# The closing of the first attention: who normalises the last softmax, who makes low parts, and what the output projection waits for

## What was changed

In the first attention alone, and in the weight splits of the mixture behind it:

- The low probabilities of step 14 are made by VectorE (after its four additions of that step), no longer by GpSimd. The normalisation and the low probabilities of step 15 go from GpSimd to VectorE too.
- GpSimd makes the last group's four low output weights directly behind its last step, and then all low parts of the router, gate and up weights (VectorE made those of router and gate); those of the down weights as before. One count, `w_lo`, replaces two.
- ScalarE makes six weight high parts behind the high outputs of step 14 (two ahead of them before), two behind the exponentials, and loads the table of the square root behind the last high probabilities.
- VectorE's order in the closing: the low outputs 2 and 3 stand behind the shift; the four additions, which had weight splits and a norm's statistics between them, stand around the transposition with only the low probabilities behind them.
- TensorE waits for the last group's output weights head by head, not for all four at once.
- GpSimd copies the third token tile behind the second down-weight split, not behind the seventh.

```diff
@@ -699,6 +699,10 @@
 
             return lay == 1 and isinstance(g, int) and (g, h) == (G - 1, 1)
 
+        def before_closing(lay, g, h):
+
+            return lay == 0 and isinstance(g, int) and (g, h) == (G - 1, 1)
+
         def att_mask(eng, lay, u, h):
             c = att[lay]
             if lay == 0:
@@ -890,10 +894,14 @@
                 if t % 2 == 0:
                     pe.wait_ge(*c("o_hi", 4 * u + t + 2))
                     pe.wait_ge(*c("o_lo", 4 * u + t + 2))
-                if t == 0 and h == 0:
+                heads_apart = isinstance(g, int) and g == G - 1
+                if t == 0 and h == 0 and not heads_apart:
                     pe.wait_ge(*c("wo_hi", 4 * g + 4))
                     pe.wait_ge(*c("wo_lo", 4 * g + 4))
                 for j in range(J):
+                    if t == 0 and h == 0 and heads_apart:
+                        pe.wait_ge(*c("wo_hi", 4 * g + j + 1))
+                        pe.wait_ge(*c("wo_lo", 4 * g + j + 1))
                     last = three(ps_b[t][:, :], o_hi[:, t, j, :], o_lo[:, t, j, :], wo_hi[:, j, :], wo_lo[:, j, :], j == 0, j == J - 1)
                 last.then_inc(c["y_done"], 1)
 
@@ -1052,15 +1060,17 @@
             last = 2 * G - 1
             for j in range(J):
                 wo_high(G - 1, j)
-            beside(0, -1)
+            if lay:
+                beside(0, -1)
             for n in range(4):
                 out_high(last - 1, n)
+            if lay == 0:
+                beside(0, -1)
             exponentials(last)
             beside(0, 0)
             probs_high(last)
-            beside(0, 1)
-            beside(0, 2)
-            beside(0, 3)
+            if lay == 0:
+                nc.scalar.preload_act_table_set("sqrt_and_others")
             for n in range(4):
                 out_high(last, n)
             ln_sd(act, lns[2 * lay + 1], 0)
@@ -1139,19 +1149,15 @@
                 if do_score:
                     att_normalise(pool, lay, us)
                 split((), (3,))
-                if do_score:
+                if do_score and not before_closing(lay, g, h):
                     att_probs_low(pool, lay, us)
 
             if lay:
                 pool.wait_ge(*c("mask_in", 16))
             att_steps(pool, step)
-            if lay == 0:
-                step(G, 0, False, False, True, False)
-                att_normalise(pool, lay, 2 * G - 1)
-                att_probs_low(pool, lay, 2 * G - 1)
-            else:
-                for j in range(J):
-                    wo_low(G - 1, j)
+            for j in range(J):
+                wo_low(G - 1, j)
+            if lay:
                 att_mask(pool, lay, 2 * G - 1, 1)
 
         def att_dve(dve, lay, beside):
@@ -1324,6 +1330,8 @@
                 if do_score:
                     turn_probs(us)
                 end(3)
+                if before_closing(lay, g, h):
+                    att_probs_low(dve, lay, us)
 
             if lay:
                 dve.wait_ge(*c("qk_in", 16))
@@ -1336,16 +1344,15 @@
 
             last, ln = 2 * G - 1, lns[2 * lay + 1]
             added = lambda i: c("y_added", 2 * (G - 1) * PAIRS + i + 1)
-            if lay == 0:
-                beside(0, -2)
             turn_scores(last, 1)
             if lay:
                 scale_scores(last)
             out_low(last - 1, 0)
             out_low(last - 1, 1)
             maxima(last)
-            out_low(last - 1, 2)
-            out_low(last - 1, 3)
+            if lay:
+                out_low(last - 1, 2)
+                out_low(last - 1, 3)
             att_shift(dve, lay, last)
             if lay:
                 add_output(last - 1, 0, 0)
@@ -1361,18 +1368,16 @@
                 ln_stat(dve, ln, 0, added)
                 ln_stat(dve, ln, 1, added)
             else:
-                beside(0, -1)
+                out_low(last - 1, 2)
+                out_low(last - 1, 3)
                 sums(last)
-                beside(0, 0)
+                att_normalise(dve, lay, last)
                 add_output(last - 1, 0, 0)
                 turn_probs(last)
-                add_output(last - 1, 0, 1)
-                beside(0, 1)
+                for t in range(1, PAIRS):
+                    add_output(last - 1, 0, t)
+                att_probs_low(dve, lay, last)
                 ln_stat(dve, ln, 0, added)
-                add_output(last - 1, 0, 2)
-                beside(0, 2)
-                add_output(last - 1, 0, 3)
-                beside(0, 3)
                 ln_stat(dve, ln, 1, added)
             out_low(last, 0)
             out_low(last, 1)
@@ -1402,18 +1407,17 @@
             sp.dma_start(r_raw[:, :, :], router_t).then_inc(c["r_in"], 16)
             sp.dma_start(u_raw[:, :, :], up_t).then_inc(c["u_in"], 16)
             sp.wait_ge(c["w_hi"], 1 + 2 * FT)
-            sp.wait_ge(c["w_lo_pool"], FT)
+            sp.wait_ge(c["w_lo"], 1 + 2 * FT)
             sp.dma_start(d_raw[:, :, :], down_t).then_inc(c["d_in"], 16)
             sp.wait_ge(c["w_hi"], len(splits))
-            sp.wait_ge(c["w_lo_pool"], 2 * FT)
+            sp.wait_ge(c["w_lo"], len(splits))
             sp.wait_ge(c["logits"], 2)
             att_load_wq(sp, 1, 0)
 
 
 
         splits = [("r", 0)] + [(w, n) for w in "gud" for n in range(FT)]
-        SPLITS = {(0, -1): (0, 1), (0, 0): (2, 3), (0, 1): (4,), (0, 2): (5,), (0, 3): (6, 7),
-                  (1, 0): (8,), (1, 1): (9, 10), (1, 2): (11, 12), (1, 3): (13, 14)}
+        SPLITS = {(0, -1): (0, 1, 2, 3, 4, 5), (0, 0): (6, 7), (1, 0): (8,), (1, 1): (9, 10), (1, 2): (11, 12), (1, 3): (13, 14)}
 
         def split_parts(m):
 
@@ -1439,10 +1443,10 @@
             raw, hi, lo = split_parts(m)
             nc.scalar.activation(hi, raw, ACT.Copy).then_inc(moe["w_hi"], 1)
 
-        def split_low(eng, m, done):
-            eng.wait_ge(moe["w_hi"], m + 1)
+        def split_low(pool, m):
+            pool.wait_ge(moe["w_hi"], m + 1)
             raw, hi, lo = split_parts(m)
-            eng.tensor_tensor(lo, raw, hi.bitcast(F32), ALU.subtract).then_inc(moe[done], 1)
+            nc.gpsimd.tensor_tensor(lo, raw, hi.bitcast(F32), ALU.subtract).then_inc(moe["w_lo"], 1)
 
         def moe_beside_pe(h, t):
             pass
@@ -1452,9 +1456,7 @@
                 split_high(nc.scalar, m)
 
         def moe_beside_dve(h, t):
-            for m in SPLITS.get((h, t), ()):
-                if splits[m][0] in "rg":
-                    split_low(nc.vector, m, "w_lo")
+            pass
 
         def gated_values(i):
 
@@ -1522,8 +1524,7 @@
             pe.wait_ge(c["w_lo"], 1)
             logits(0)
             pe.wait_ge(*att[0]("y_added", 2 * G * PAIRS))
-            pe.wait_ge(c["w_lo"], 1 + FT)
-            pe.wait_ge(c["w_lo_pool"], FT)
+            pe.wait_ge(c["w_lo"], 1 + 2 * FT)
             up(0, 0, 0)
             ln_turn(pe, lns[1], PAIRS)
             ln_turn(pe, lns[1], PAIRS + 1)
@@ -1538,7 +1539,7 @@
             hidden_t(0)
 
             def finish():
-                pe.wait_ge(c["w_lo_pool"], 2 * FT)
+                pe.wait_ge(c["w_lo"], len(splits))
                 down(0, 0)
                 hidden_t(1)
 
@@ -1599,6 +1600,7 @@
                 hidden_hi(i - 1)
                 silu(i, 1)
 
+            act.wait_ge(c["w_lo"], 1 + FT)
             tokens(0, 0)
             ln_sd(act, lns[1], 1)
             logits(0)
@@ -1642,8 +1644,8 @@
 
         def moe_pool(pool):
             c = moe
-            for n in range(FT):
-                split_low(pool, 1 + FT + n, "w_lo_pool")
+            for m in range(1 + 2 * FT):
+                split_low(pool, m)
             pool.wait_ge(*att[0]("y_added", 2 * G * PAIRS))
             nc.gpsimd.memset(x_top[:, :, :], -1.0).then_inc(c["top_clear"], 1)
 
@@ -1672,8 +1674,9 @@
             tokens(0, 0)
             tokens(1, 1)
             for n in range(FT):
-                split_low(pool, 1 + 2 * FT + n, "w_lo_pool")
-            tokens(2, 0)
+                split_low(pool, 1 + 2 * FT + n)
+                if n == 1:
+                    tokens(2, 0)
             pool.wait_ge(c["x_w"], 1)
             tile(0, 0, False)
             tile(1, 1, False)
```

## The program it belongs to

```python
x = x + tanh(g_xattn[0]) * attention0(layernorm(x), ctx, Wq, Wk, Wv, Wo)   # 32 heads of 128, 8 key groups, masked
x = x + tanh(g_ffn[0])   * moe0(layernorm(x), gate_w, u, g, d)             # softmax router, top 2 of 16, silu(x g) * (x u)
x = x + tanh(g_xattn[1]) * attention1(layernorm(x), ctx, ...)              # with normed queries and keys
x = x + tanh(g_ffn[1])   * lora1(layernorm(x), A, B, Wr)                   # top 2 of 4

# attention0, the core:
scores = where(mask == 0, -1e9, q @ k.T / sqrt(128)); attn = softmax(scores); out = (attn @ v) @ Wo
```

## Where the time went without the edit

| what | value |
|---|---|
| time, median of 3 | 1282.54 us (1282.13 to 1285.5) |
| the profiled execution | 1283.73 us, its span 1281.9 us |
| TensorE matmul busy | 1210.1 us, 94% |
| VectorE busy | 851.5 us, 66% |
| GpSimd busy | 577.3 us, 45% |
| ScalarE busy | 428.2 us, 33% |
| mean granted TensorE clock | 0.978 |
| chain of waits that ended last, share of the span | TensorE 69%, VectorE 12%, GpSimd 7%, issue 6%, ScalarE 3% |

### Profiler output for the unedited kernel

One profiled execution on the slowest core, in us unless ns is written; L12 is line 12 of the kernel. 1 busy time (PEld: TensorE's weight loads), 2 busy tenths in 40 slices (PEclk: granted clock), 3 DMA queues, 4 the chain that ended last, 5 costly groups with the idle time before them and its releaser, 6 DMA issues.

```text
span 1281.9 us, 16859 instructions
## 1 busy us (share of the span) xinstructions
PE 1210.1 (94%) x6160; PEld 958.6 (75%) x6160; DVE 851.5 (66%) x1482; ACT 428.2 (33%) x732; POOL 577.3 (45%) x394
## 2 busy tenths in 40 slices
PE   7999999799999999999799999899999999999887
PEld 6887878587777777777587887577777777777665
DVE  4656635987888788888943125857666666667595
ACT  5144151222222223223342125444334444343422
POOL 4431432556757667565243112345455454554500
PEclk9999999899999999999899999899999999999996
DMA  7853830912222121212010003203122122211001
GB/s 263 271 152 112 256 121 8 315 57 74 74 81 74 47 76 65 82 42 99 1 58 33 1 0 129 83 9 107 42 74 74 49 70 77 74 41 42 33 1 66
DMA packets 57248, 106.73 MB, mean 83 GB/s; under 512 B 3504, under 2 KB 36272, under 8 KB 51824
## 3 DMA queue, kind: packets, MB, share of 16 engines
q1 hardware_dynamic: 56672, 105.04, 23.8%
q0 software_dynamic: 384, 1.05, 0.2%
q10 hardware_dynamic: 144, 0.00, 0.0%
HBM read 78.81 MB, written 27.26 MB: 83 GB/s over the span
## 4 chain that ended last, share of the span: by engine, by line
PE 69%; DVE 12%; POOL 7%; issue 6%; ACT 3%; DMA 1%; SPq 1%; POOLq 0%; ACTq 0%; DVEq 0%
PE ps_b L215 11%; PE ps_b L217 11%; PE ps_b L216 11%; PE ps_q L215 9%; PE ps_q L216 9%; PE ps_q L217 9%; PE ps_s L863 2%; PE ps_b L884 2%; DVE r_s L1192 2%; POOL qT L1084 2%; POOL wo_lo L1077 2%; PE ps_q L850 1%; POOL wq_lo L682 1%; DVE o_lo L1235 1%; PE ps_s L257 1%
## 5 line engine op out<-in xcount | busy, mean ns | idle before, releaser
L215 PE MATMUL ps_b<-wo_hi,o_hi 128*128 128x512 f32 x512 | 202.9, 396 | 14.6 <-POOL wo_lo L1077 11.5
L215 PE MATMUL ps_q<-hT_hi,wq_hi 128*128 128x512 f32 x512 | 207.5, 405 | 4.5 <-ACT qT L978 4.4
L217 PE MATMUL ps_b<-wo_hi,o_lo 128*128 128x512 f32 x512 | 201.3, 393 | 0.0
L216 PE MATMUL ps_b<-wo_lo,o_hi 128*128 128x512 f32 x512 | 201.1, 393 | 0.0
L216 PE MATMUL ps_q<-hT_lo,wq_hi 128*128 128x512 f32 x512 | 200.1, 391 | 0.0
L217 PE MATMUL ps_q<-hT_hi,wq_lo 128*128 128x512 f32 x512 | 199.7, 390 | 0.0
L1235 DVE TENSOR_TENSOR o_lo<-ps_b,o_hi 128x512 fp32r<-128x512 f32 x128 | 82.4, 685 | 77.3 <-ACT o_hi L1003 75.9
L1244 DVE SCALAR_TENSOR_TENSOR x_sb<-ps_b,gates,x_sb 128x512 f32<-128x512 f32 x128 | 92.5, 727 | 60.8 <-PE ps_b L217 60.3
L1084 POOL TENSOR_TENSOR qT<-q_t 128x512 f32<-128x512 f32 x64 | 88.8, 1387 | 96.3 <-DVE q_t L1172 96.3
L215 PEld LDWEIGHTS ps_q<-hT_hi,wq_hi 128*128 128x128 f32 x512 | 96.3, 188 | 41.6 <-issue 14.1
L215 PEld LDWEIGHTS ps_b<-wo_hi,o_hi 128*128 128x128 f32 x512 | 97.2, 190 | 38.9 <-issue 15.4
(11 more groups left out here) (235 smaller groups left out, 2391.3 us busy)
## 6 DMA issues: line engine op xcount, KB each, us to landing
wq_raw<-in_wq SPq DMA_DIRECT2D x16, 1024.0 KB, 4.8
wo_raw<-in_wo SPq DMA_DIRECT2D x16, 1024.0 KB, 4.9
v_hi_spill<-vs_hi SPq DMA_DIRECT2D x16, 512.0 KB, 5.7
v_lo_spill<-vs_lo SPq DMA_DIRECT2D x16, 512.0 KB, 6.7
kT<-kT_spill SPq DMA_DIRECT2D x32, 256.0 KB, 3.4
v_hi<-v_hi_spill SPq DMA_DIRECT2D x16, 512.0 KB, 3.7
v_lo<-v_lo_spill SPq DMA_DIRECT2D x16, 512.0 KB, 4.5
kw_raw<-in_wk SPq DMA_DIRECT2D x4, 1024.0 KB, 8.7
```

Source lines behind the costliest of these rows:

```text
L215: nc.tensor.matmul(dst, l_hi, r_hi, start=first, stop=False)
L216: nc.tensor.matmul(dst, l_hi, r_lo, start=False, stop=False)
L217: return nc.tensor.matmul(dst, l_lo, r_hi, start=False, stop=last)
```

## Expected

Around 600 to 690 us TensorE was taken as bounded by what feeds it. The closing's 4.1 us and the third token tile's 3.6 sum to 7.7 us: 1282.54 to about 1274.8 us, range 1271.0 to 1279.0.

## Timing with the edit

Run time stayed within half a per cent, down by 0.28%.

The changed kernel took 1278.54 us (median of 17) where the kernel before took 1281.74 us (median of 17): ratio 0.9972, 95% interval 0.9963 to 0.9981, so about 3.6 us faster by the ratio and 3.2 us by the medians. Forecast were 1274.8 us and a gain of 7.7 us; the time lies in the range of 1271.0 to 1279.0, half a microsecond from its end, and the gain was less than half of the forecast. Ratios go by undisturbed executions alone: one of the twelve executions of the kernel with only the closing changed took 1727.29 us at a granted clock of 0.652 and is not in its ratio.

A forecast was written before the change was run, and what follows sets the result against it.

The forecast's parts named there:

- the two terms: TensorE around 600 to 690 us: 4.1 us from the first attention's closing, 3.6 us from the third token tile's earlier copy.
- third-tile gain: Third token tile's low part on GpSimd, ready long before: TensorE's 3.05 us idle goes, brief routing wait, net 3.6 us.
- The earlier start of the output projection: First idle stretch, 4.25 us, in the closing: TensorE starts at about 610 us instead of 611.74, waiting for VectorE's low outputs.
- The closing, forecast at 4.1 us: First attention's end: last value products at about 625.8 us instead of 629.93, 4.1 us gained, the earlier projection start included.
- the double of their duration: VectorE's closing softmax: maxima, shift and perhaps normalisation run at doubled duration while GpSimd works almost without pause to about 620 us.
- VectorE's relief: In the closing VectorE sheds eight weight splits, some 6.5 us in all, and gains the normalisation and low probabilities.
- what stands behind the closing shifts along: Behind the last value products, the additions, norms and up-weight splits keep their order and move earlier with the 4.1 us.

## Review

### Why the prediction came out as it did: the third token tile gave the gain, and GpSimd's splits ate the closing's

The closing is what stands behind the last step of the first attention: VectorE's chain of the last softmax (maxima, shift, sums, normalisation, low probabilities), and on TensorE the output projection of step 14, the last value products (the last probabilities times the values) and their projection. The measured gain, 3.6 us by the ratio 0.9972 (0.9963 to 0.9981) and 3.2 us by the medians, comes from one line behind it: GpSimd copies the low part of the third token tile behind the second down-weight split and no longer behind the seventh. With this put back and all else changed, the kernel took 1283.13 us beside 1281.47 for the kernel before, ratio 1.0012 (1.0004 to 1.0021). The reordered closing gave no time, because VectorE's small instructions waited for the weight splits that the change had moved to GpSimd. That the time of 1278.54 us still lies in the range, half a microsecond from its end, says nothing for the closing: the range was wide enough to take one of the two terms at nothing.

- **Direction and place of the third-tile gain: right.** The prediction had 3.6 us net: 3.05 us of TensorE idle time and the slow matmuls behind it, less a short wait for routing. The stretch from the first gate product to the first hidden turn fell from 34.56 to 30.50 us, 4.1 us, with 0.67 us waited for the routed values. The copy moved from 679.76 to 668.75 us.
- **The earlier start of the output projection: right, and worth nothing.** It was to start at about 610 us instead of 611.74, held by VectorE's low outputs, and started at 610.12. It then stopped for 2.46 us in its middle, as the low outputs of its second half stand behind the delayed shift on VectorE.
- **The closing, forecast at 4.1 us: this term failed.** The last value products were to start at 625.8 us, and started at 629.88, where it was 629.93; counted from the normalisation of step 14, where both executions can be compared, that is 0.9 us of gain. The step in it that was mis-sized is the contention of VectorE with GpSimd. The prediction knew of it, and gave the maxima, the shift and perhaps the normalisation the double of their duration beside a busy GpSimd. But the softmax chain has two groups of four small instructions (32x32, a median of 0.18 us each), and each of the four maxima waited for a whole GpSimd instruction: 5.03 us for the group, where 0.77 is its length undisturbed. The shift took 2.25 us instead of 1.2, about the double, and the four sums, which the prediction had left as they were, 2.27 instead of 0.77. That is 6.8 us more on the chain than undisturbed (4.3, 1.0 and 1.5), and 5.8 of it lies on eight small instructions that take 1.5 us undisturbed. A wait that doubles a long instruction made the group of four maxima six and a half times as long. The prediction gives no sum of the chain, so this is an estimate from the rows: against its doubled durations the maxima are 3.5 us longer and the sums, taken undisturbed, 1.5, the shift 0.15 and the normalisation (1.23 us) 1.2 shorter, some 3.7 us net, where the term missed by 3.2.
- **That the waiting costs this time is shown; TensorE's own path comes next behind it.** With the router and gate splits held back on GpSimd until the last normalisation, and nothing else changed, the maxima took 0.77 us, the shift 1.23 and the sums 0.77, the last value products came 3.0 us earlier, and the kernel took 1273.72 us, 4.8 us below the changed kernel (3.7 by the ratios; ratio to the kernel before 0.9943, 0.9929 to 0.9956). The products then come 27.06 us behind the normalisation of step 14, 3.9 us less than the 30.98 of the kernel before: about the forecast 4.1, but only with the maxima, the shift and the sums undisturbed. Of the 6.8 us that the chain won, 3.8 didn't reach TensorE, as the last two additions, ahead of the low probabilities in VectorE's order, waited 0.88 and 1.97 us for the output projection, and the low probabilities now ran beside the splits (1.96 us instead of 1.22). With each of those splits cut in two instructions of 0.72 us the maxima took 2.82 us, the last value products came 2.6 us earlier and the kernel took 1275.8 us: the wait is that for the GpSimd instruction under way. The Trainium skill, "SBUF — State Buffer", section "Who interferes with whom", says that a VectorE instruction with two SBUF inputs contends with GpSimd instructions that read SBUF, and that whoever has the shared port keeps it for the whole instruction. The rows agree: the maxima, the shift and the sums, with two SBUF inputs, wait; the reduction to maxima, with one, took 1.21 us beside GpSimd's output-weight splits.
- **VectorE's relief was bought at its own cost, and was read wrong.** The prediction put the eight low parts that left VectorE at some 6.5 us. Their rows in the kernel before sum to 8.7 us, 2.95 for the two beside GpSimd's normalisation and 2.43 for one beside its low probabilities, long only because they ran beside these; the last two of the eight (1.28 us) stood behind the addition that released the last value products, and freed nothing ahead of it. The same eight on GpSimd ran from 611.15 to 622.8 us, right beside the chain that ends last, and cost that chain 6.8 us of waiting.
- **That what stands behind the closing shifts along is not shown for so small a gain.** The first gate product of the mixture came 53.48 us behind the normalisation of step 14, where it was 53.52: the 0.9 us were gone, as the stretch between took 23.40 us instead of 22.54. In the changed kernel's profile the granted clock was 0.79 of full speed in the ten microseconds from 633 us, behind idle stretches of 2.73 and 0.77 us: a part of them ran at the 1.2 GHz level, matmuls 0.43 us apart instead of 0.23. In the profile of the kernel before it was 1.00, the 2.4 GHz level, behind idle stretches of 5.42 and 0.79 us. Such a dip isn't tied to the edit: two other kernels whose first closing is that of the kernel before had clocks of 0.74 and 0.73 there and took 23.41 and 24.50 us for the same stretch. So what the closing is worth can't be read from one profile more finely than about 2 us. The Trainium skill, "TensorE: Matmul & The Clock Gate", section "Part 1: The HAM clock gate (the "warmup" mystery)", says of a kernel's start that the same kernel shows different numbers of slow matmuls from run to run; the profiles of these three kernels with the same first closing, at clocks of 1.00, 0.74 and 0.73, agree, in a kernel's middle. With the splits held back, the stretch took 22.54 us again at a clock of 1.00, and the gain did shift along.
- **The second attention was overlooked.** The head-by-head wait has no condition on the layer, and the prediction priced it for the first attention alone. In the second, TensorE starts its projection 2.4 us earlier and the last value products follow 22.08 us behind the ones before, where it was 22.06: GpSimd's output weights and the mask behind them set that time. The edit put into the kernel before alone took 1282.32 us beside 1281.68 (ratio 1.0002, 0.9989 to 1.0014).
- **What stays open.** The third-tile copy alone in the kernel before gave a ratio of 0.9988 (0.9976 to 1.0000), 2.4 us by the medians, though its trace shows the full 4.1 us in its stretch; in the changed kernel the same line is worth 4.6 us. Taking the early start out of the second attention in the kernel with only the closing changed gave 1.3 us back, on another chip, while adding it to the kernel before cost 0.6. These differences of 1 to 2 us were not settled. They are of the size in which the executions of one kernel differ with the granted clock: of 23 executions of the kernel before on one chip, eight lie at 1278.9 to 1279.8 us with a mean clock of 0.983 or 0.984, and five at 1282.9 to 1283.7 us with 0.977 to 0.980.

### What to carry to other kernels

Before moving work from VectorE to GpSimd, look at what VectorE does at that time: each instruction of it with two SBUF operands, however small, may wait for a whole GpSimd instruction, so count the instructions on the critical chain, and not only their busy time. Bulk work for GpSimd belongs into a stretch in which VectorE's chain isn't the last to end, or, where it must overlap, into shorter instructions (here halves gave 2.7 us back and waiting for the chain 4.8, by the medians; 1.9 and 3.7 by the ratios). And an engine's in-order queue is worth reading for one small copy behind bulk work: moving one 0.6 us copy ahead of five splits was the whole gain. Ask, too, what ends last once the wait is gone: here it was TensorE's output projection, so that a chain shorter by 6.8 us gave 3.0.

### What the runs showed of the hardware

A VectorE instruction of 32x32 elements on two SBUF operands took 0.18 us undisturbed, 1.26 us on average beside GpSimd instructions of 1.27 us, and 0.71 us beside ones of 0.72 us; that one VectorE instruction gets in behind each GpSimd instruction is how these lengths read, no more than that. GpSimd waits in its turn: a split of 0.72 us took 1.72 us when it met a VectorE shift. That four instructions with 0.8 us of work could become the costliest item of a softmax chain had not been expected.
